# Softmax row sums in four column quarters of TensorE, their inverses spread by small copies

**Trace summary.** How to read it: one execution, slowest core, us unless ns; L and a number is a source line. 1 busy time by engine, 2 the same in 40 slices (tenths; PEclk the granted TensorE clock), 3 DMA queues, 4 the chain that set the end, 5 groups by cost and what they waited for, 6 DMA issues and landing times.

```text
span 1271.8 us, 20873 instructions
## 1 busy us (share of the span) xinstructions
PE 1204.5 (95%) x6448; PEld 837.6 (66%) x6448; DVE 849.5 (67%) x1347; ACT 762.4 (60%) x976; POOL 599.7 (47%) x646
## 2 busy tenths in 40 slices
PE   5989999999999999999999999999588999999996
PEld 4764566666656666666666665656257878888886
DVE  7747668577586775766757768576769565554554
ACT  4466676676776767767667677677625444342433
POOL 2456655675756756676576575676603410000000
PEclk9998999999999999999999999999799999999998
DMA  4594442523524326234252351424012200000000
GB/s 161 223 284 121 93 100 55 130 51 91 125 47 109 70 71 141 49 91 89 55 138 49 91 116 47 110 61 107 1 63 71 87 1 18 1 16 0 0 16 17
DMA packets 56519, 100.68 MB, mean 79 GB/s; under 512 B 25449, under 2 KB 31977, under 8 KB 56073
## 3 DMA queue, kind: packets, MB, share of 16 engines
q1 hardware_dynamic: 56475, 100.14, 30.9%
HBM read 34.89 MB, written 14.81 MB: 39 GB/s over the span
## 4 chain that ended last, share of the span: by engine, by line
PE 79%; DVE 8%; issue 3%; ACT 3%; SPq 2%; POOL 2%; DMA 2%; ACTq 0%; POOLq 0%; DVEq 0%
PE PS L459 28%; PE PS L596 18%; PE PS L574 11%; PE PS L575 10%; PE PS L730 7%; PE PS L612 5%; DVE stats L1143 1%; SPq L368 1%; PE PS L717 1%; ACT PR L885 1%; ACT PR L905 1%; DVE yacc L1334 1%; POOL PR L1045 1%; DMA X<-in_x 1%; DVE XTl L1171 1%
## 5 line engine op out<-in xcount | busy, mean ns | idle before, releaser
L885 ACT ACTIVATE PR<-PS 128x1024 f32<-128x1024 f32 (+1 forms) x320 | 300.6, 939 | 249.9 <-PE PS L575 231.9
L905 ACT ACTIVATE PR<-PR 128x1024 f32<-128x1024 f32 (+1 forms) x320 | 312.9, 978 | 0.0
L596 PE MATMUL PS<-PR,VS 128*64 128x512 f32 (+3 forms) x1536 | 284.5, 498 | 5.9 <-POOL PR L1045 5.9
L574 PE MATMUL PS<-QSa,KKa 128*128 128x512 f32 (+3 forms) x768 | 269.5, 362 | 7.0 <-ACT PR L885 5.4
L575 PE MATMUL PS<-QSb,KKb 68*128 68x512 f32 (+3 forms) x768 | 256.3, 350 | 0.0
L1045 POOL TENSOR_SCALAR_AFFINE_SELECT PR<-PR 128x256 f32<-128x256 f32 x256 | 119.1, 479 | 199.7 <-ACT PR L905 199.7
L574 PEld LDWEIGHTS PS<-QSa,KKa 128*128 128x128 f32 x768 | 147.1, 192 | 85.7 <-ACT PR L885 43.3
L596 PEld LDWEIGHTS PS<-PR,VS 128*64 128x64 f32 x1536 | 99.6, 138 | 157.2 <-issue 130.6
L459 PE MATMUL PS<-XTh,WF 128*128 (+1 forms) x528 | 179.6, 401 | 2.2 <-DVE yacc L1493 1.9
L1054 POOL TENSOR_TENSOR sumf<-sumf,PR 128x512 f32<-128x512 f32 x128 | 160.8, 1285 | 9.6 <-ACT PR L905 9.6
L575 PEld LDWEIGHTS PS<-QSb,KKb 68*128 68x128 f32 x768 | 147.4, 192 | 14.3
(11 more groups left out here) (146 smaller groups left out, 2093.6 us busy)
## 6 DMA issues: line engine op xcount, KB each, us to landing
QSa<-ST SPq DMA_DIRECT2D x256, 128.0 KB, 2.4
QSb<-ST SPq DMA_DIRECT2D x128, 128.0 KB, 2.5
KKa<-ks_scratch SPq DMA_DIRECT2D x64, 128.0 KB
WFr<-in_wf SPq DMA_DIRECT2D x17, 384.0 KB, 3.0
ks_scratch<-ST SPq DMA_DIRECT2D x6, 1024.0 KB, 4.3
v_scratch<-V SPq DMA_DIRECT2D x2, 2048.0 KB, 8.0
KKb<-ks_scratch SPq DMA_DIRECT2D x32, 128.0 KB
VS<-v_scratch SPq DMA_DIRECT2D x16, 256.0 KB, 3.4
```

What stands on the lines that cost most here:

```text
L574: pe.matmul(dst, KKa[b][:, keys], QSa[:, 2 * p + hh, q], start=True, stop=False)
L596: mm = pe.matmul(CTX[s0 // CH][DH * hh:DH * (hh + 1), s0 % CH:s0 % CH + w], VS[b][:, t, :], PR[:, u % NP, col:col + w], start=v in CHUNK_S ...
L885: act.activation(PR[:, u % NP, 0:w], SC[:, u % 2, 0:w], ACT.Tanh, scale=1.0 / (CAP * DH ** 0.5)).then_inc(tanh_done, 1)
L905: act.activation(PR[:, u % NP, 0:w], PR[:, u % NP, 0:w], ACT.Exp, scale=CAP).then_inc(exp_done, 1)
```

**Old kernel.**

| quantity | value |
|---|---|
| time, median of 3 runs | 1273.74 us (1271.06 to 1281.5) |
| the profiled execution, its own time | 1273.54 us |
| its span in the profile | 1271.8 us |
| mean granted TensorE clock | 0.981 |
| busy: PE / DVE / ACT / POOL | 1204.5 / 849.5 / 762.4 / 599.7 us |
| share of PE in the chain that ended last | 79% of the span |
| L612 (row sums) in that chain | 5% of the span |
| VectorE idle before L1261, waiting for L612 | 72.1 us |

**Task.**

```python
scores = (jnp.einsum('bhsd,bhtd->bhst', q, k) + alibi[None]) / math.sqrt(D_HEAD)
scores = 30.0 * jnp.tanh(scores / 30.0)
scores = jnp.where(causal[None, None], scores, -jnp.inf)
probs = jax.nn.softmax(scores, axis=-1)
ctx = jnp.einsum('bhst,bhtd->bhsd', probs, v)
return ctx.transpose(0, 2, 1, 3).reshape(N, S, H * D_HEAD) @ Wo + bo
```

**Patch.** The two products of a row sum, each 64 columns of ones against 512 queries of one head, become four products of 32 columns of ones against 256 queries of one head. Each writes its own 32 partitions and the first 256 columns of the PSUM bank. So a partition quarter holds half a chunk of one head. VectorE then transposes 256 columns, inverts 8 columns, brings the inverses to the partitions where they are wanted with eight copies of 32 partitions by 8 columns, and transposes 512 columns back as before. An inversion has 11 counted VectorE steps where it had 3.

```diff
         TS = EO[1][:, 0, :]
+        INV, SPREAD = EO[1][:, 1, 0:8], EO[1][:, 1, 16:32]
...
-                for hh in range(2):
-                    mm = pe.matmul(SUM[c][DH * hh:DH * (hh + 1), :], ones[:], acc[:, hh, :], start=True, stop=True,
+                for quarter in range(4):
+                    hh, half = divmod(quarter, 2)
+                    mm = pe.matmul(SUM[c][32 * quarter:32 * (quarter + 1), 0:CH // 2], ones[:, 0:32],
+                                   acc[:, hh, CH // 2 * half:CH // 2 * (half + 1)], start=True, stop=True,
                                    skip_group_check=True)
                 mm.then_inc(sums_done, 1)
...
                 squares = TS.rearrange("p (s j) -> p s j", j=32)
-                own.add(dve.transpose(TS, SUM[c]))
-                own.wait()
-                own.add(dve.reciprocal(squares[:, :, 0], squares[:, :, 0]))
-                own.wait()
-                own.add(dve.transpose(SUM[c].rearrange("p (s j) -> p s j", j=32), squares[:, :, 0:1].broadcast_to([P, CH // 32, 32])))
+                own.add(dve.transpose(TS[:, 0:CH // 2], SUM[c][:, 0:CH // 2]))
+                own.wait()
+                own.add(dve.reciprocal(INV, squares[:, 0:8, 0]))
+                own.wait()
+                for quarter in range(4):
+                    for half in range(2):
+                        source = 2 * (quarter // 2) + half
+                        own.add(dve.tensor_copy(SPREAD[32 * quarter:32 * (quarter + 1), 8 * half:8 * (half + 1)],
+                                                INV[32 * source:32 * (source + 1), :]))
+                own.wait()
+                own.add(dve.transpose(SUM[c].rearrange("p (s j) -> p s j", j=32), SPREAD.unsqueeze(2).broadcast_to([P, CH // 32, 32])))
```

More of the change, by code:

```diff
@@ L1463, in body @@
                         own.add(dve.tensor_copy(yacc[:, t:t + TPC, :], BO[:].unsqueeze(1).broadcast_to([P, TPC, D])))
-            steps = B * (4 * 3 + 2 + 4 + 2 * 5)
+            steps = B * (4 * 11 + 2 + 4 + 2 * 5)
             body(0, first=True)
```

**Predicted.** The prediction took TensorE to bound the attention. A row-sum saving of 24 us (from 19 to 29), less about 7 us lost in waits for VectorE, left 17 us and gave 1257 us, with a range of 1242 to 1280.

**Effect.** Change in run time: +7.2%.

The changed kernel takes 1366.05 us (median, 1364.66 to 1367.82) where the kernel before takes 1272.43 us in the same comparison. The ratio is 1.072, with a 95% interval of 1.0668 to 1.0773. It is about 94 us slower, 1.46 us for each of the 64 row sums.

What follows compares the result with a forecast made beforehand.

Steps and rivals of the forecast that it cites:

- TensorE as the bound of the attention: In the attention stretch, TensorE was taken as the bound, busy 785.70 of 810 us.
- 242 us of idle time on VectorE: In the attention, VectorE's idle time beside 567.76 us of work; it could hold the longer inversions, but not everywhere.
- the last addition ended only 0.44 us ahead of the row sum: Last addition into `sumf`: little slack, so a quarter to a half of the saving was counted lost in VectorE waits.
- Its other slack: Multiplication ends at 585.70, products it might hold back begin no sooner than 586.88: 1.2 us of slack remain.
- The step that a row sum takes 0.45 to 0.6 us: Row sum on TensorE: 0.45 to 0.6 us with weight loads instead of 0.91, saving 19 to 29 us over 64 calls.
- The rival that only two quarters run at a time: Row sum: eight instructions need 0.86 us, nothing saved; part of the 1290 us case; slower by over 1% had chance 0.14.
- The small copies, the step that failed: VectorE's inversion: eight small copies at 85 to 169 ns each, 0.7 to 1.35 us.
- an inversion 0.3 to 1.0 us longer: On VectorE, each inversion gets 0.3 to 1.0 us longer, 20 to 65 us in all.
- the term of its sum that failed: Waits for VectorE where its queue is dense: about 7 us lost from the 24 us saving.
- the first transpose: First transpose of the inversion on VectorE: loses half of its 0.72 us.
- The strongest way to a slower kernel: Nothing saved on row sums, dense VectorE stretches delayed 0.5 us in half of 64 calls: 1290 us; slower chance 0.14.

**Why the prediction was wrong.**

**The outcome and its cause.** The forecast was 1257 us; the kernel took 1366, 7.2% more than before. The main cause is that the eight small copies of each inversion, which bring the inverses to the partitions where they are wanted, wait for GpSimd. A copy that starts while a GpSimd instruction runs ends about 22 ns after that instruction, be it a mask of 0.40 us or an addition of 1.3 us, and where the next GpSimd instruction has begun by then, the next copy meets that one. So eight copies took 3.51 us on average and up to 9.7, and an inversion 4.99 us in the mean instead of 1.77. When the eight copies were made reciprocals, on the same partitions and in the same order, none took over 0.202 us, the eight mostly took 1.78 us, and the kernel fell from 1366 to 1289 us. Without the copies it took 1260 us. The Trainium skill has a rule for this, on the page "SBUF — State Buffer" in "Who interferes with whom": a VectorE copy from SBUF to SBUF can enter a mode that takes the port pair it shares with GpSimd, and the instruction that comes second is blocked for the whole of the first. The trace agrees with the wait: 164 ns for the 304 copies that found GpSimd idle, 761 ns for the 208 others. That it is a port they wait for, no run here shows.

**What bounds the kernel.** The prediction started from TensorE as the bound of the attention, with 242 us of idle time on VectorE. That held for the kernel before and not for the one after. Much of the idle time of VectorE could not be used: the inversion stands ahead of the last additions into `sumf` in its queue, and TensorE's next row sum waits for these. That wait was 5.4 us in all before and 61.4 us after; it was 22.5 us with reciprocals in place of the copies, and 6.0 us without copies. The last addition, now later, also met GpSimd in 14 of 32 cases and then took 1.82 us instead of 0.69. The prediction saw the place (the last addition ended only 0.44 us ahead of the row sum) but took the delay to be small. Its other slack, 1.2 us behind the multiplication of the context, was overrun only twice, for 5.2 us in all.

**The narrow products.** The step that a row sum takes 0.45 to 0.6 us if the products for all four quarters of the columns run together was right: from the first product to what follows it is 0.569 us at the full clock, against 0.910. The rival that only two quarters run at a time fell. With the four narrow products alone and the old inversion the kernel took 1258.6 us, a gain of 12.6 us where 64 times 0.34 is 22 us: TensorE idled 6.4 us longer in the profiled execution. Its waits for GpSimd's masks rose from 5.9 to 9.0 us and those for one VectorE result (the tile `ST`) from 2.7 to 5.9, 6.3 us together.

**The small copies, the step that failed.** The prediction took 0.085 to 0.169 us a copy from an instruction that ran late in the kernel, while no GpSimd instruction was running, and so made an inversion 0.3 to 1.0 us longer. Measured are 0.44 us a copy (eight in 3.51 us), and an inversion 3.2 us longer. It had no term for a wait for GpSimd. From this followed the term of its sum that failed: 7 us of the saving were to be lost in waits for VectorE, and the whole change lost 107 us against the narrow products alone (1366.05 against 1258.6). A small miss is the first transpose, which was to lose half of its 0.72 us and lost 0.27. In the price of the copies two things were mis-sized. The wait for GpSimd is 8 copies at 3.51 us instead of 1.52 (the shortest group), 2.0 us an inversion. The other part is the spacing with GpSimd out of the way. Instructions that read or write another group of 32 partitions (a quarter) than the one ahead do not overlap it: eight reciprocals that moved between quarters as the copies do stood 0.22 to 0.23 us apart, each starting 0.03 us after the end of the one ahead, and eight over all partitions 0.074 us apart, each starting before the one ahead had ended. The kernel took 1289.2 us with the moving ones, 1272.4 with each reading and writing in the same quarter, 1268.7 over all partitions and 1260.2 with none, against 1271.2 to 1273.8 before. So even without GpSimd's part the spread costs 29 us, more than the 12.6 us that the narrow products gain. The Trainium skill's page "VectorE: DVE Perf Modes", in "Two Vector instructions with no wait between them", has this as a model: an instruction whose start quadrant differs from the last one's waits until everything earlier has finished. The spacings of 0.22 to 0.23 and 0.074 us agree.

**The bound on the other side.** The strongest way to a slower kernel was given as 1290 us, with products that run two at a time and an inversion 0.5 us longer. It had the right place (dense stretches of VectorE's queue) and the wrong cause, and it was 76 us too low. With the old products and the new inversion alone the kernel took 1377.4 us in a single run.

**The clock.** The mean granted clock was 0.946 of 2.4 GHz, against 0.981 before and with the narrow products alone. TensorE's busy time in the changed kernel is 33.8 us above that of the narrow products alone, which have the same 6704 matrix instructions, and its idle time 72.5 us: together the 106.3 us between the two spans. Of the idle time 56.0 us are the longer waits for the last addition. Most of the busy time is the lower clock behind these waits. In 14 of the steps of the attention TensorE waits 3.6 to 4.1 us for that addition, and the clock is at 1.2 GHz during or right behind the wait, for 3.4 or 6.8 us. The row sum and the twelve products behind it then take 3.9 to 4.6 us, against 2.44 us at 2.4 GHz. These differences add up to 27 us, an estimate of what the clock cost. In the kernel before TensorE has no such wait in the attention, and the granted clock stays at 2.4 GHz from 120 to 875 us.

**What to carry to other kernels.**

Price a small VectorE instruction from a stretch in which GpSimd is as busy as where it is to go, and look at the minimum and maximum of a line, not at its mean: a copy from SBUF to SBUF can last until GpSimd is done with what it is doing, where the reciprocals here and the transposes to and from PSUM did not. To move values between groups of partitions by many small instructions costs each one its full length, since they do not overlap. An engine with idle time in the sum has none where another engine waits for the next thing in its queue; what is put ahead of such a thing is paid by the one that waits, and on TensorE it is paid again by the lower clock after the wait.

**What the runs showed of the hardware.**

- Eight products of 32 columns by 256 (two for each of four quarters) run in 0.569 us at a granted clock of 2.4 GHz, where four of 64 columns by 512 need 0.910 us; the eight weight loads did not prevent it.
- A VectorE copy of 8 elements from SBUF to SBUF lasts until about 22 ns after the end of the GpSimd instruction that it meets, up to 2.995 us where it met two. The reciprocals from SBUF to SBUF (191 to 202 ns) and the transposes from SBUF to PSUM in 32 by 32 squares (726 to 730 ns in L1274) show no such wait in the same places.
- Additions on VectorE with both inputs in SBUF meet it too. The last addition into `sumf` (L1322) took 692 ns in the mean of the 18 times in which GpSimd was idle at its start, and 1816 ns in the mean of the 14 others.
- Small VectorE instructions over all partitions start 0.072 to 0.077 us apart though each lasts 0.15 to 0.2 us; reciprocals with a step to another quarter start only 0.03 us after the one ahead has ended.
- In a wait of 4.05 us TensorE's granted clock went from 2.4 to 1.2 GHz and stayed there for 6.8 us; the row sum and twelve products behind the wait took 4.53 us instead of 2.44.
